# Splitting a payload between the two factors of a one-hot product, for every second column of a scatter by matmul

## The chip, the cores and the metric

The kernel runs on 1 core of one Trainium2 chip. The metric is the device time of one execution in microseconds (us). Engines are called PE (TensorE, with PEld for its weight loads), DVE (VectorE), ACT (ScalarE), POOL (GpSimd) and SP (SyncE, which here issues DMAs only). The span of a profiled execution runs from its first instruction to its last one.

## The reference

A graph of 3125 nodes with 256 features and 50000 edges (`src`, `dst`) goes through three graph convolutions, a mixture of 16 experts, a graph attention layer and a mixture of 8 experts. What bears on this change is the sum over edges, which each of the graph layers takes:

```python
msg = h[src]
agg = jax.ops.segment_sum(msg, dst, num_segments=h.shape[0])
...
edge_index = jnp.stack([src, dst])
x = x + _L0_gnn_ref(_layernorm(x, axis=-1), L0_gnn_W0, ..., src, dst)
```

The kernel does not use the order in which the edges come. It sorts them itself, by the window of 128 nodes of their source and by the group of 800 nodes of their target, into chunks of 128 slots. The stage that puts each edge into its slot is where the change lies.

## The kernel before

The 50000 edges lie in SBUF as 125 partitions by 400 columns (`EP`, `EM`). `place_edges` handles them in these steps, one after the other.

1. A chain of DVE operations over whole 125x400 tiles, lines 598 to 610, each waiting for the one ahead of it (`link`). It makes the window, the group, `power` (the bits of a power of two that encodes the source's place in its window) and `part_a` (1024 plus the target's place in its group, an integer of 11 bits).
2. 100 bucket masks (line 612) and 100 matmuls that count them (line 700), then the bases of the buckets, and two DMAs on SP's queue (line 684) that carry rows of column sums into the masks' tile. SP issues these after the loads that were handed to it as `jobs`.
3. 100 rank matmuls (line 714), each copied under its mask by DVE (line 650). Out of this comes a slot number for every edge, split into `chunk` (which of 496 chunks) and `lane` (which of 128 places in it).
4. The slot stage, lines 658 to 666 on DVE, 688 to 694 on ACT, 718 to 724 on PE. It goes over the 400 columns in 50 batches of 8. For each column DVE writes two one-hot matrices in f16. `lane_hot` (line 663, 125x128) is a plain compare of a row of numbers with the edge's lane. `chunks` (line 665, 125x496) is a compare with the edge's chunk, multiplied in the same instruction by `part_a`. ACT multiplies `lane_hot` by `power` and writes bf16 (`lane_p`, line 693). PE takes `lane_p` as weights and `chunks` as the moving matrix (line 722) and adds the product into one PSUM bank, `slot`. In the end each word of `slot` holds `power * part_a` of the one edge that lies there, and DVE takes it apart by its bits (lines 670 to 676).

`lane_hot`, `lane_p` and `chunks` have two halves, one batch each. From the third batch on, DVE and ACT wait for `used`, which PE raises at the end of each batch, so neither gets more than two batches ahead of PE. ACT waits for the column's `lane_hot` (`lane_ready`), and PE for the column's `chunks` and `lane_p` (`chunk_ready`, `scaled`). The order on each engine is that of the code, fully unrolled. After the slot stage, `count_edges` (from line 744) does something alike with other sizes: its line 776 writes one-hots of 128 elements and its line 778 plain compares of 800 elements, both in f16 with one scalar per partition.

Of the kernel before, what the change touches and what calls it, by code (L numbers as in the profile page):

```python
# [20 lines left out]
F32 = mybir.dt.float32  # L21
F16 = mybir.dt.float16
BF16 = mybir.dt.bfloat16
# [3 lines left out]
ALU = mybir.AluOpType  # L27
ACT = mybir.ActivationFunctionType
AX = mybir.AxisListType

P = 128
# [5 lines left out]
EP = 125  # L37
# [5 lines left out]
EC = -(-((EDGES + BUCKETS * P) // P) // 16) * 16  # L43
# [123 lines left out]
def room(k, at, shape, dt=F32):  # L167


    n = 1  # L170
    for d in shape:
        n *= d
    words = n if dt in (F32, I32) else -(-n // 2)
    flat = k.big[:, at:at + words]
    if dt != F32:
        flat = flat.bitcast(dt)
    flat = flat[:, 0:n]
    if len(shape) > 1:
        names = "abcd"[:len(shape)]
        flat = flat.rearrange(f"p ({' '.join(names)}) -> p {' '.join(names)}", **dict(zip(names[1:], shape[1:])))  # L180
    return flat, at + words


def phase(k, name):

    ctx = ExitStack()

    def sem(n):
        k.spent.append(k.nc.alloc_semaphore(f"{name}_{n}"))
        return k.spent[-1]  # L190

    sb = lambda n, s, d=F32: ctx.enter_context(k.nc.sbuf_tensor(f"{name}_{n}", s, d))
    return ctx, sem, sb
# [345 lines left out]
def place_edges(k, s, jobs):  # L539
# [9 lines left out]
    ctx, sem, sb = phase(k, "edges")  # L549
    with ctx:  # L550
        chain, hot_ready, totals, counted, based, col_ready, col_moved, past_ready, mapped, ranked, picked = (
            sem(n) for n in ("chain", "hot_ready", "totals", "counted", "based", "col_ready", "col_moved", "past_ready",
                             "mapped", "ranked", "picked"))
        lane_ready, scaled, chunk_ready, used, placed = (
            sem(n) for n in ("lane_ready", "scaled", "chunk_ready", "used", "placed"))
        batch = 8
        at = s.free

        def edges(dt=F32):
            nonlocal at  # L560
            here, at = s.edges(k, at, dt)
            return here

        def wide(shape, dt=F32):
            nonlocal at
            here, at = room(k, at, shape, dt)
            return here
# [6 lines left out]
        col_i, col_j = wide([EM], I32)[0:BUCKETS, :], wide([EM], I32)[0:BUCKETS, :]  # L574
        col = wide([2, EM], F16)[0:BUCKETS]
        past = wide([EC])[0:BUCKETS, :]
        lane_hot, lane_p = wide([2, batch, P], F16)[0:EP], wide([2, batch, P], BF16)[0:EP]
        assert at <= E0 * 2048
        chunks = room(k, 0, [2, batch, EC], F16)[0][0:EP]
        small = sb("small", [P, 8])  # L580
        count_i, region = sb("count_i", [P, 1], I32), sb("region", [1, EC], I32)
        coef = sb("coef", [P, P])
# [7 lines left out]
        slot = ps[:, 7, 0:EC]  # L590
# [5 lines left out]
        def _(dve):  # L596
            link = Chain(dve, chain)
# [7 lines left out]
                link(dve.scalar_tensor_tensor(group, dst_f, float(g * GROUP), group, ALU.is_ge, ALU.add))  # L605
            link(dve.scalar_tensor_tensor(part_a, group, -float(GROUP), dst_f, ALU.mult, ALU.add))
            link(dve.tensor_scalar(part_a, part_a, float(MANTISSA), None, ALU.add))
            link(dve.scalar_tensor_tensor(key, win, float(GROUPS), group, ALU.mult, ALU.add))
            for a in (*acc, zero):
                link(dve.memset(a, 0.0))  # L610
# [43 lines left out]
            link(dve.tensor_scalar(int_b, int_a, 7, None, ALU.logical_shift_right))  # L654
            link(dve.tensor_copy(chunk, int_b))
            link(dve.tensor_scalar(int_b, int_a, 127, None, ALU.bitwise_and))
            link(dve.tensor_copy(lane, int_b))
            for n in range(batches):
                if n >= 2:
                    dve.wait_ge(used, n - 1)  # L660
                for r in range(batch):
                    one = slice(n * batch + r, n * batch + r + 1)
                    dve.tensor_scalar(lane_hot[:, n % 2, r, :], k.iota_h[0:EP, 0:P], lane[:, one], None,  # L663
                                      ALU.is_equal).then_inc(lane_ready, 1)
                    dve.tensor_scalar(chunks[:, n % 2, r, :], k.iota_h[0:EP, 0:EC], chunk[:, one], part_a[:, one],  # L665
                                      ALU.is_equal, ALU.mult).then_inc(chunk_ready, 1)
            dve.wait_ge(placed, 1)
            number, low = k.dst_local[:, 0:EC], k.dst_slot[:]
            bits = s.number[:].bitcast(I32)
# [16 lines left out]
        @block.scalar  # L686
        def _(act):
            for n in range(batches):
                if n >= 2:
                    act.wait_ge(used, n - 1)  # L690
                for r in range(batch):
                    act.wait_ge(lane_ready, n * batch + r + 1)
                    act.activation(lane_p[:, n % 2, r, :], lane_hot[:, n % 2, r, :], ACT.Copy,  # L693
                                   scale=power[:, n * batch + r:n * batch + r + 1].bitcast(F32)).then_inc(scaled, 1)

        @block.tensor
        def _(pe):
            for b in range(BUCKETS):
                pe.wait_ge(hot_ready, b + 1)
                last = pe.matmul(sum_t, k.column[0:EP, BUCKETS - 1 - b:2 * BUCKETS - 1 - b], s.hot[0:EP, b, :],  # L700
                                 start=(b == 0), stop=(b == BUCKETS - 1))
            last.then_inc(totals, 1)
            pe.wait_ge(counted, 1)
            pe.matmul(base_ps, k.before[B, B], count, start=True, stop=True)
            pe.matmul(ends_ps, k.upto[B, B], count, start=True, stop=True).then_inc(based, 1)
            pe.wait_ge(past_ready, 1)
            pe.matmul(owner_ps, k.ones[B, 0:1], past, start=True, stop=True)
            pe.matmul(group_ps, coef[B, :], past, start=True, stop=True)
            pe.matmul(row_ps, ends, k.ident[B, B], start=True, stop=True).then_inc(mapped, 1)
            pe.wait_ge(col_moved, 32)  # L710
            for b in range(BUCKETS):
                if b >= 2:
                    pe.wait_ge(picked, b - 1)
                pe.matmul(ranks[b % 2], k.upto_x[0:EP + 2, 0:EP], s.hot[0:EP + 2, b, :], start=True,
                          stop=True).then_inc(ranked, 1)
            pe.wait_ge(picked, BUCKETS)
            pe.matmul(slot, k.zero_h[:, 0:P], k.iota_h[:, 0:EC], start=True, stop=False, skip_group_check=True)
            for n in range(EM):
                h, r = n // batch % 2, n % batch
                pe.wait_ge(chunk_ready, n + 1)  # L720
                pe.wait_ge(scaled, n + 1)
                last = pe.matmul(slot, lane_p[:, h, r, :], chunks[:, h, r, :], start=False, stop=False, skip_group_check=True)  # L722
                if r == batch - 1:
                    last.then_inc(used, 1)
            pe.matmul(slot, k.zero_h[:, 0:P], k.iota_h[:, 0:EC], start=False, stop=True, skip_group_check=True).then_inc(placed, 1)
# [1509 lines left out]
```

## Time and profile before

| | us |
|---|---|
| median of 3 runs | 2826.44 (2825.83 to 2826.97) |
| the profiled execution, its own time | 2825.04 |
| span of the profiled execution | 2823.0 |
| slot stage, first `lane_hot` (113.59) to the read of `slot` (306.85) | 193.26 |
| DVE chain of step 1 and the fills behind it, from 6.67 to the first mask at 13.55 | 6.88 |

The profiled execution is 1.4 us faster than the median, and 2.0 us of its time lie outside its span. The kernel consists of many stages with barriers between them. The shares of busy time over the whole span (PE 79%, DVE 60%, ACT 27%) therefore tell little of one stage, and each stage has to be read by itself. The profile's chain of work that ended last reaches back over only about the last hundredth of the span, all in the final stage, so it doesn't cover the slot stage either.

In the rows, a duration is the time from an instruction's start to its end. Instructions of one engine overlap: the next one may start before the last has ended. What an instruction costs its engine in a row of such instructions is the distance from its start to the next start, which is called its pitch here.

### The profile page before, as it was taken

The page shows a single profiled execution, that of the slowest core. Times are in us where ns is not written, and L with a number is a line of the kernel's source. Part 1 is how long each engine was busy: PE and PEld are TensorE (multiplying, and loading weights), DVE is VectorE, ACT ScalarE, POOL GpSimd, SP SyncE. Part 2 cuts the span into 40 slices and gives each one's busy share as a digit, 9 for nine tenths or more (in the row PEclk, how much of TensorE's full clock was granted, in tenths as well). Part 3 has the DMA queues.
Part 4 walks back from the last instruction along what each step waited for, and adds up shares of the span by engine and source line. Part 5 has one row for each costly group of instructions (what it writes and reads, how often), then busy time and mean ns, then how long its engine had stood idle before and what let it go on. Part 6 is the DMA issues. An engine that isn't in the chain of part 4 may idle for free. (4 is left out here: it accounts for less than half of the span.)

```text
span 2823.0 us, 48043 instructions
## 1 busy us (share of the span) xinstructions
PE 2242.1 (79%) x13787; PEld 1706.2 (60%) x13788; DVE 1692.0 (60%) x5152; ACT 757.4 (27%) x1991; POOL 1114.2 (39%) x1135
## 2 busy tenths in 40 slices
PE   6877788848999999899619998167888888138997
PEld 3211333326887888788619995156766666138993
DVE  7999999964333232222473435857777777873335
ACT  0388677522111111000222323021111110132331
POOL 0000000003770773476025551157777775214550
PEclk7699999968999999999659997578878787559996
DMA  3000122133343342433342223041111111002224
GB/s 76 1 1 1 45 94 95 62 108 88 99 120 103 91 126 71 116 106 83 116 176 68 72 69 117 3 151 30 30 29 30 29 30 21 28 19 66 67 69 147
DMA packets 230513, 201.21 MB, mean 71 GB/s; under 512 B 57898, under 2 KB 203390, under 8 KB 230360
## 3 DMA queue, kind: packets, MB, share of 16 engines
q1 hardware_dynamic: 158664, 131.01, 15.0%
q0 software_dynamic: 38816, 48.30, 7.2%
q10 hardware_dynamic: 32880, 19.99, 2.2%
q8 instruction: 79, 1.29, 0.2%
q14 instruction: 74, 0.61, 0.1%
HBM read 136.81 MB, written 61.88 MB: 70 GB/s over the span
## 5 line engine op out<-in xcount | busy, mean ns | idle before, releaser
L1166 PE MATMUL ps<-big 128*128 128x256 bf16 (+1 forms) x5625 | 636.7, 274 | 19.7 <-DMA big<-convs_held 19.7
L1166 PEld LDWEIGHTS ps<-big 128*128 128x128 f16 x5625 | 550.9, 98 | 94.5 <-DMA big<-convs_held 20.5
L1984 POOL DMA_INDIRECT gat_sum_msg<-gat_table,gat_sum_idx x416 | 392.9, 944 | 197.6 <-issue 124.6
L1118 POOL DMA_INDIRECT order_packed<-edges,order_at x416 | 398.2, 957 | 142.6 <-issue 137.9
L2018 PE MATMUL ps<-big,gat_sum_hot 128*128 128x260 f32 x832 | 264.8, 473 | 82.1 <-DVE big L2074 82.1
L2018 PEld LDWEIGHTS ps<-big,gat_sum_hot 128*128 128x128 f32 x832 | 181.0, 234 | 146.7 <-DVE big L2074 118.1
L806 PE MATMUL ps<-big 128*128 128x400 f16 x992 | 210.9, 338 | 35.3 <-DVE big L776 21.8
L1727 PEld LDWEIGHTS ps<-moe_experts_x_t,moe_experts_w 128*128 128x128 f32 x1920 | 228.6, 196 | 4.8 <-issue 1.8
L1727 PE MATMUL ps<-moe_experts_x_t,moe_experts_w 128*128 128x128 f32 x1920 | 229.1, 279 | 1.0 <-DVE moe_experts_x_t L1679 1.0
L963 POOL IOTA regroup_slot<- 128x416 f32 x1 | 0.5, 482 | 576.4 <-POOLq L868 576.4
L1738 PE MATMUL ps<-big,moe_experts_hid_t 128*128 x960 | 217.8, 380 | 3.3 <-ACT moe_experts_hid_t L1665 3.3
L2074 DVE TENSOR_TENSOR big<-big,ps 128x260 f32 x416 | 176.8, 425 | 70.7 <-PE ps L2018 34.4
L778 DVE TENSOR_SCALAR big<-iota_h,slots_number 128x800 f16<-128x800 f16 x496 | 214.3, 432 | 0.0
L1665 ACT ACTIVATE moe_experts_hid_t<-ps,moe_b_t 128x128 f32<-128x128 f32 x480 | 136.2, 369 | 285.7 <-PE ps L1727 285.3
L1649 POOL DMA_INDIRECT y_table<-moe_experts_y,moe_target x120 | 126.3, 1053 | 188.7 <-DVE moe_experts_y L1700 169.0
L693 ACT ACTIVATE big<-big 125x128 bf16<-125x128 f16 x400 | 160.6, 401 | 137.6 <-DVE big L663 106.0
L1738 PEld LDWEIGHTS ps<-big,moe_experts_hid_t 128*128 128x128 f32 x960 | 178.1, 190 | 26.2 <-issue 4.7
L806 PEld LDWEIGHTS ps<-big 128*128 128x128 f16 x992 | 95.2, 96 | 151.3 <-issue 110.6
L1683 DVE COPY moe_experts_w<-big 128x1024 f32 x124 | 92.2, 744 | 157.5 <-PE ps L1727 157.5
L722 PE MATMUL ps<-big 125*128 125x496 f16 x400 | 149.3, 376 | 45.3 <-ACT big L693 10.6
L665 DVE TENSOR_SCALAR big<-iota_h,big 125x496 f16<-125x496 f16 x400 | 175.9, 440 | 0.0
L1306 DVE SCALAR_TENSOR_TENSOR convs_v<-ps,deg_in,conv_b 128x256 f32<-128x256 f32 x75 | 36.3, 484 | 217.7 <-PE ps L1166 216.6
(380 smaller groups left out, 3147.3 us busy)
## 6 DMA issues: line engine op xcount, KB each, us to landing
big<-counts SPq DMA_DIRECT2D x120, 480.0 KB, 5.5
counts<-big SPq DMA_DIRECT2D x100, 200.0 KB, 1.9
big<-in_L_ffn_w SPq DMA_DIRECT2D x8, 2048.0 KB, 13.6
pieces<-big ACTq DMA_DIRECT2D x75, 192.0 KB, 2.4
big<-in_L_ffn_W SPq DMA_DIRECT2D x4, 2048.0 KB, 17.2
big<-y_table SPq DMA_DIRECT2D x28, 256.0 KB, 7.2
order_packed<-edges,order_at POOLq DMA_INDIRECT x416
gat_sum_msg<-gat_table,gat_sum_idx POOLq DMA_INDIRECT x416, 2.4
```

The costliest lines, as they stand in the source:

```text
L665: dve.tensor_scalar(chunks[:, n % 2, r, :], k.iota_h[0:EP, 0:EC], chunk[:, one], part_a[:, one], ALU.is_equal, ALU.mult).then_inc(chunk_re ...
L693: act.activation(lane_p[:, n % 2, r, :], lane_hot[:, n % 2, r, :], ACT.Copy, scale=power[:, n * batch + r:n * batch + r + 1].bitcast(F32)) ...
L722: last = pe.matmul(slot, lane_p[:, h, r, :], chunks[:, h, r, :], start=False, stop=False, skip_group_check=True)
L778: dve.tensor_scalar(numbers[:, n % (2 * batch), 0:GROUP], k.iota_h[:, 0:GROUP], s.number[:, n:n + 1], None, ALU.is_equal).then_inc(number_ ...
L806: last = pe.matmul(flat[:, bass.ds(here[n % batch] + j * 512, width)], rows[:, n // batch % 2, n % batch, :], numbers[:, n % (2 * batch), ...
L1118: pool.indirect_dma_start(out=slots.packed[:, c:c + 1], out_offset=None, in_=edges[:, :], in_offset=bass.IndirectOffsetOnAxis(ap=slots.at[ ...
L1166: last = pe.matmul(sums[u % 2][:, 0:width], adj[:, jj % 2, w, i * P:(i + 1) * P], part[:, n % 2, q, w, 0:width], start=(w == 0 and q == 0) ...
L1727: last = pe.matmul(ps[:, 4 + r % 2, f * P:(f + 1) * P], w1[:, r % 2, h * FF + f * P:h * FF + (f + 1) * P], x_t[:, r % 2, h * P:(h + 1) * P ...
L1738: last = pe.matmul(ps[:, 6 + r % 2, 0:D], hid_t[:, r % 2, f * P:(f + 1) * P], w2[:, :, f * D:(f + 1) * D], start=(f == 0), stop=(f == KF - 1))
L1984: pool.indirect_dma_start(out=msg[:, g, c, :], out_offset=None, in_=table[:, :], in_offset=bass.IndirectOffsetOnAxis(ap=idx[:, g, c:c + 1] ...
L2018: pe.matmul(sums[c], hot[:, g, c, :], val[:, g % 2, c, :], start=True, stop=True).then_inc(summed, 1)
L2074: dve.tensor_tensor(here, here, sums[c], ALU.add).then_inc(added, 1)
```

## The change

`part_a` has 11 bits. In every second column (kind "d" in `kinds = "dndndndn"`, r = 0, 2, 4, 6 of each batch) it is no longer multiplied into `chunks`. It is split once for all columns into `head` (`part_a` without its lowest three bits) and `rest` (those three bits), both multiplied by `power`. In such a column ACT scales `lane_hot` twice, by `head` and by `rest`, into `lane_p` and a new tile `lane_l`; the chunk one-hot is a plain compare; and PE adds two products, one with each. The other columns (kind "n") stay as they were. The split costs six whole-tile DVE operations in the chain of step 1.

```diff
+        kinds = "dndndndn"
+        hots = [r for r in range(batch) if kinds[r] != "g"]
+        scalings = [sum(2 if x == "d" else x == "n" for x in kinds[:r + 1]) for r in range(batch)]
...
+            link(dve.tensor_copy(int_b, part_a))
+            link(dve.tensor_scalar(int_a, int_b, 7, None, ALU.bitwise_and))
+            link(dve.tensor_copy(rest, int_a))
+            link(dve.tensor_tensor(head, part_a, rest, ALU.subtract))
+            link(dve.tensor_tensor(head, head, power.bitcast(F32), ALU.mult))
+            link(dve.tensor_tensor(rest, rest, power.bitcast(F32), ALU.mult))
...
-            link(dve.tensor_copy(lane, int_b))
+            dve.tensor_copy(lane, int_b).then_inc(located, 1)
+            dve.wait_ge(located, 1)
...
-                    dve.tensor_scalar(chunks[:, n % 2, r, :], k.iota_h[0:EP, 0:EC], chunk[:, one], part_a[:, one],
-                                      ALU.is_equal, ALU.mult).then_inc(chunk_ready, 1)
+                    if kinds[r] == "d":
+                        made = dve.tensor_scalar(chunks[:, n % 2, r, :], k.iota_h[0:EP, 0:EC], chunk[:, one], None,
+                                                 ALU.is_equal)
+                    else:
+                        made = dve.tensor_scalar(chunks[:, n % 2, r, :], k.iota_h[0:EP, 0:EC], chunk[:, one], part_a[:, one],
+                                                 ALU.is_equal, ALU.mult)
+                    made.then_inc(chunk_ready, 1)
...
+                    if kinds[r] == "d":
+                        act.activation(lane_p[:, n % 2, r, :], hot, ACT.Copy, scale=head[:, one]).then_inc(scaled, 1)
+                        act.activation(lane_l[:, n % 2, r, :], hot, ACT.Copy, scale=rest[:, one]).then_inc(scaled, 1)
+                    else:
+                        act.activation(lane_p[:, n % 2, r, :], hot, ACT.Copy, scale=power[:, one].bitcast(F32)).then_inc(scaled, 1)
...
+                if kinds[r] == "d":
+                    pe.matmul(slot, lane_l[:, h, r, :], chunks[:, h, r, :], start=False, stop=False, skip_group_check=True)
                 last = pe.matmul(slot, lane_p[:, h, r, :], chunks[:, h, r, :], start=False, stop=False, skip_group_check=True)
```

The code is unrolled, so what stands on each engine can be listed. On DVE, in the chain of step 1, before (line 607 is the last operation that makes `part_a`):

```order
L603 TENSOR_SCALAR big<-big 125x400
L605 SCALAR_TENSOR_TENSOR big<-big 125x400 x2
L606 SCALAR_TENSOR_TENSOR big<-big 125x400
L607 TENSOR_SCALAR big<-big 125x400
L608 SCALAR_TENSOR_TENSOR big<-big 125x400
L610 MEMSET big 125x400 x2
```

and in the changed kernel, whose line 613 is the old line 607 and whose line 620 is the old line 608:

```order
L612 SCALAR_TENSOR_TENSOR big<-big 125x400
L613 TENSOR_SCALAR big<-big 125x400
L614 CAST big<-big 125x400
L615 TENSOR_SCALAR big<-big 125x400
L616 CAST big<-big 125x400
L617 TENSOR_TENSOR big<-big 125x400
L618 TENSOR_TENSOR big<-big 125x400
L619 TENSOR_TENSOR big<-big 125x400
L620 SCALAR_TENSOR_TENSOR big<-big 125x400
L622 MEMSET big 125x400 x2
```

Six operations stand newly between the making of `part_a` and the key; nothing else moved there.

On ACT, in the slot stage, with the semaphores that each waits for, before (16 columns, then the first columns of later batches):

```order
3 L693 ACTIVATE big<-big 125x128 [waits edges_lane_ready] x16
4 L693 ACTIVATE big<-big 125x128 [waits edges_lane_ready,edges_used]
5 L693 ACTIVATE big<-big 125x128 [waits edges_lane_ready] x7
6 L693 ACTIVATE big<-big 125x128 [waits edges_lane_ready,edges_used]
7 L693 ACTIVATE big<-big 125x128 [waits edges_lane_ready] x7
```

and in the changed kernel, one batch and the start of the next (line 714 writes `lane_p` from `head`, line 715 `lane_l` from `rest`, line 717 is the old line 693):

```order
27 L714 ACTIVATE big<-big 125x128 [waits edges_lane_ready,edges_used]
28 L715 ACTIVATE big<-big 125x128
29 L717 ACTIVATE big<-big 125x128 [waits edges_lane_ready]
30 L714 ACTIVATE big<-big 125x128 [waits edges_lane_ready]
31 L715 ACTIVATE big<-big 125x128
32 L717 ACTIVATE big<-big 125x128 [waits edges_lane_ready]
33 L714 ACTIVATE big<-big 125x128 [waits edges_lane_ready]
34 L715 ACTIVATE big<-big 125x128
35 L717 ACTIVATE big<-big 125x128 [waits edges_lane_ready]
36 L714 ACTIVATE big<-big 125x128 [waits edges_lane_ready]
37 L715 ACTIVATE big<-big 125x128
38 L717 ACTIVATE big<-big 125x128 [waits edges_lane_ready]
```

Where ACT had 8 operations for a batch it has 12 now; line 715 waits for nothing of its own.

## Rows read from the trace of the kernel before

**Rows 1.** Part 1 of the page: busy time, share of the span, count

```profile
PE 2242.1 (79%) x13787; PEld 1706.2 (60%) x13788; DVE 1692.0 (60%) x5152; ACT 757.4 (27%) x1991; POOL 1114.2 (39%) x1135
```

**Rows 2.** Busy time by stretch: us, busy (count) by engine, granted clock, DMA

```profile
13.55:31.00 17.45, 17.13 (x88) 12.36 (x89) 17.45 (x101) 0.00 (x0) 0.00 (x0) 1.00 1.00 163
57.00:113.59 56.59, 48.08 (x85) 15.07 (x84) 50.37 (x91) 0.00 (x0) 0.00 (x0) 0.50 0.00 0
113.59:306.85 193.26, 149.50 (x401) 38.34 (x401) 192.38 (x800) 160.59 (x400) 0.00 (x0) 0.98 0.00 1
```

**Rows 3.** Waits in 113.59 to 306.85: us in total, times, longest

```profile
PEld ps L722 <- DVE big L665: 156.5, 400, 2.9
ACT big L693 <- DVE big L663: 106.0, 1, 106.0
PE ps L722 <- ACT big L693: 10.6, 49, 2.4
```

**Rows 4.** Timeline in the slot stage: start, duration, engine, line

```profile
200.09 0.28 DVE L663 TENSOR_SCALAR big<-iota_h,big 125x128 f16<-125x128 f16 x1
200.25 0.44 DVE L665 TENSOR_SCALAR big<-iota_h,big 125x496 f16<-125x496 f16 x1
200.44 0.10 PEld L722 LDWEIGHTS ps<-big 125*128 125x128 bf16 x1 [0.38 <-DVE big L665]
200.57 0.28 DVE L663 TENSOR_SCALAR big<-iota_h,big 125x128 f16<-125x128 f16 x1
```

**Rows 5.** Line 693: duration ns min/median/max, first and last start us

```profile
L693 ACT ACTIVATE big<-big x400: 401/401/404, 113.9 to 305.7; 125x128 bf16<-125x128 f16 x134
```

**Rows 6.** Timeline of DVE in `count_edges`

```profile
311.60 0.25 DVE L776 TENSOR_SCALAR big<-iota_h,slots_row 128x128 f16<-128x128 f16 x1
311.76 0.43 DVE L778 TENSOR_SCALAR big<-iota_h,slots_number 128x800 f16<-128x800 f16 x1
312.10 0.25 DVE L776 TENSOR_SCALAR big<-iota_h,slots_row 128x128 f16<-128x128 f16 x1
```

**Rows 7.** Timeline of ACT in the first expert sort, then line 484's durations

```profile
1447.53 1.57 ACT L484 ACTIVATE moe_sort_both<-moe_sort_lane_hot,moe_part_a 128x128 f16<-128x128 f16 x5 [32.83 <-DVE moe_sort_lane_hot L459]
1452.54 0.69 ACT L484 ACTIVATE moe_sort_both<-moe_sort_lane_hot,moe_part_a 128x128 f16<-128x128 f16 x2 [0.93 <-DVE moe_sort_lane_hot L459]
...
L484 ACT ACTIVATE moe_sort_both<-moe_sort_lane_hot,moe_part_a x100: 384/386/403, 1447.5 to 2540.0; 128x128 f16<-128x128 f16 x100
```

**Rows 8.** Timeline of ACT in the convolutions, both with a semaphore wait

```profile
641.92 0.39 ACT L1201 CAST big<-convs_rest 128x256 bf16<-128x256 f32 x1
642.22 0.36 ACT L1196 CAST big<-ps 128x256 bf16<-128x256 f32 x1
```

**Rows 9.** Timeline of PE, 19 matmuls of 400 columns, then durations of two lines

```profile
29.82 3.38 PE L700 MATMUL ps<-big,column 125*100 125x400 f16 x19
...
L700 PE MATMUL ps<-big,column x100: 332/333/572, 13.9 to 32.9; 125*100 125x400 f16 x100
L722 PE MATMUL ps<-big x400: 368/370/574, 114.4 to 306.2; 125*128 125x496 f16 x134
```

**Rows 10.** Timeline of DVE in the chain of step 1

```profile
10.30 0.57 DVE L606 SCALAR_TENSOR_TENSOR big<-big 125x400 f32<-125x400 f32 x1
10.91 0.37 DVE L607 TENSOR_SCALAR big<-big 125x400 f32<-125x400 f32 x1
11.32 0.58 DVE L608 SCALAR_TENSOR_TENSOR big<-big 125x400 f16<-125x400 f32 x1
```

**Rows 11.** Timeline, the last load on SP's queue and the DMAs of line 684

```profile
28.98 3.07 SPq L1521 DMA_DIRECT2D moe_b_sb<-in_L_ffn_b  x1
...
38.41 1.83 SPq L684 DMA_DIRECT2D big<-big  x2
```

**Rows 12.** Timeline at the end of the slot stage

```profile
305.32 0.33 DVE L663 TENSOR_SCALAR big<-iota_h,big 125x128 f16<-125x128 f16 x1
305.48 0.49 DVE L665 TENSOR_SCALAR big<-iota_h,big 125x496 f16<-125x496 f16 x1
306.20 0.10 PEld L722 LDWEIGHTS ps<-big 125*128 125x128 bf16 x1 [0.39 <-DVE big L665]
306.85 0.68 DVE L670 COPY slots_number<-ps 128x496 f32<-128x496 f32 x1 [0.88 <-PE ps L725]
```

More of the change, by code:

```diff
@@ L553, in place_edges @@
                              "mapped", "ranked", "picked"))
-        lane_ready, scaled, chunk_ready, used, placed = (
-            sem(n) for n in ("lane_ready", "scaled", "chunk_ready", "used", "placed"))
+        located, lane_ready, scaled, chunk_ready, used, placed = (
+            sem(n) for n in ("located", "lane_ready", "scaled", "chunk_ready", "used", "placed"))
         batch = 8
+        kinds = "dndndndn"
+        hots = [r for r in range(batch) if kinds[r] != "g"]
+        scalings = [sum(2 if x == "d" else x == "n" for x in kinds[:r + 1]) for r in range(batch)]
         at = s.free
@@ L576, in place_edges @@
         past = wide([EC])[0:BUCKETS, :]
+        head, rest = edges(), edges()
         lane_hot, lane_p = wide([2, batch, P], F16)[0:EP], wide([2, batch, P], BF16)[0:EP]
         assert at <= E0 * 2048
-        chunks = room(k, 0, [2, batch, EC], F16)[0][0:EP]
+        chunks, after = room(k, 0, [2, batch, EC], F16)
+        lane_l = room(k, after, [2, batch, P], BF16)[0][0:EP]
+        chunks = chunks[0:EP]
         small = sb("small", [P, 8])
@@ L662, in _ @@
                     one = slice(n * batch + r, n * batch + r + 1)
-                    dve.tensor_scalar(lane_hot[:, n % 2, r, :], k.iota_h[0:EP, 0:P], lane[:, one], None,
-                                      ALU.is_equal).then_inc(lane_ready, 1)
-                    dve.tensor_scalar(chunks[:, n % 2, r, :], k.iota_h[0:EP, 0:EC], chunk[:, one], part_a[:, one],
-                                      ALU.is_equal, ALU.mult).then_inc(chunk_ready, 1)
+                    if kinds[r] != "g":
+                        dve.tensor_scalar(lane_hot[:, n % 2, r, :], k.iota_h[0:EP, 0:P], lane[:, one], None,
+                                          ALU.is_equal).then_inc(lane_ready, 1)
+                    if kinds[r] == "d":
[5 more added lines that the diff above has]
+                    made.then_inc(chunk_ready, 1)
             dve.wait_ge(placed, 1)
@@ L690, in _ @@
                     act.wait_ge(used, n - 1)
[L691 to L694, printed above, removed]
+                for i, r in enumerate(hots):
+                    one, hot = slice(n * batch + r, n * batch + r + 1), lane_hot[:, n % 2, r, :]
+                    act.wait_ge(lane_ready, n * len(hots) + i + 1)
+                    if kinds[r] == "d":
[3 more added lines that the diff above has]
+                        act.activation(lane_p[:, n % 2, r, :], hot, ACT.Copy, scale=power[:, one].bitcast(F32)).then_inc(scaled, 1)
         @block.tensor
@@ L718, in _ @@
             for n in range(EM):
-                h, r = n // batch % 2, n % batch
+                b, h, r = n // batch, n // batch % 2, n % batch
                 pe.wait_ge(chunk_ready, n + 1)
-                pe.wait_ge(scaled, n + 1)
+                pe.wait_ge(scaled, b * scalings[-1] + scalings[r])
+                if kinds[r] == "d":
+                    pe.matmul(slot, lane_l[:, h, r, :], chunks[:, h, r, :], start=False, stop=False, skip_group_check=True)
                 last = pe.matmul(slot, lane_p[:, h, r, :], chunks[:, h, r, :], start=False, stop=False, skip_group_check=True)
```

## The prediction

> **What bounds the kernel now.** Start with part 1 of the page [rows 1] and see that it doesn't answer the question: PE is the busiest engine over the span, but the change touches one stage. So the next view is the busy time by stretch [rows 2]. Its row for the slot stage, 193.26 us long, shows DVE busy for 192.38, ACT for 160.59 and PE for 149.50. Durations overlap, so this alone doesn't prove that DVE is the bound. The waits of the stage do [rows 3]. PE's weight load waited 400 times, once for each column, for DVE's line 665 (156.5 us in all), and DVE doesn't appear as a waiter at all, so the look-ahead of two batches (`used`) never holds it. ACT is released by DVE too: it starts every 0.48 us though one of its operations takes only 0.401 [rows 5]. The pace is therefore DVE's, and the timeline gives it [rows 4]: line 663 starts at 200.09, line 665 at 200.25, the next 663 at 200.57. The 128-element compare has a pitch of 0.16 us and the 496-element compare-and-multiply one of 0.32, together 0.48 a column. From the first start at 113.59 to the last at 305.32 [rows 2, 12] there are 399 steps: 191.73 / 399 = 0.4805, the same.
>
> **The chunk one-hot, cheaper on DVE.** The trace has no plain compare of 496 elements with one scalar per partition, but it has that instruction at 128 and at 800 elements, in `count_edges` [rows 6]. Line 776 (128) starts at 311.60, line 778 (800) at 311.76, the next 776 at 312.10: pitches of 0.16 and 0.34. A line through both gives (0.34 - 0.16) / 672 = 0.268 ns an element, and at 496 elements 0.16 + 368 x 0.268 ns = 0.259 us. The compare-and-multiply takes 0.32 [rows 4], so a d column saves 0.06 us of DVE and there are 200 of them: **-12.0 us** if DVE remains the bound. DVE's pace is then 0.96 - 0.06 = 0.90 us for a pair of columns, and the stage needs 200 x 0.90 = 180 us and a tail instead of 192. The bounds of this price: 0.16, the pitch of the 128-element compare, from below, and the 0.32 it has today from above.
>
> **The second scaling, on ACT.** ACT now has three operations in each pair, and this is what decides. Its duration is 0.401 us [rows 5], and three durations are 1.203, more than DVE's 0.90. But a duration isn't a pitch. In the stage of before ACT always waits for DVE, so no row there shows its pitch. The expert sort does: line 484 is the same operation (a Copy of 128 f16 elements scaled by one number per partition), and ACT issues five in a row [rows 7]. Five end 1.57 us after the first start, and one takes 0.386, so the pitch is (1.57 - 0.386) / 4 = 0.296. The pair in [rows 7] splits that: the first after an idle moment has 0.69 - 0.386 = 0.304, the following three (1.57 - 0.386 - 0.304) / 3 = 0.293. A pair of columns then costs ACT 0.304 + 2 x 0.293 = 0.890, with 0.01 to spare against 0.900. That is 99% of DVE's pace, so ACT is very nearly a second bound but doesn't set the pace. What line 484 lacks is a semaphore wait in the middle of the row, and the changed ACT has one on two of its three operations. In the convolutions line 1196 carries a wait and still starts 0.30 after line 1201, which takes 0.39 [rows 8]: it starts ahead of the other's end by 0.09, just as line 484 does (0.386 - 0.293). I take from this that a wait that is already satisfied costs nothing here. The bounds of ACT's pitch: 0.293 and 0.401.
>
> A rule is worth weighing here. The Trainium skill ("VectorE: DVE Perf Modes", the section on the TRN2 errata) says that operations which read SBUF pay a fixed latency each and advises tiles of at least 512 elements, which speaks against putting 200 more 128-element operations on ACT. The trace agrees that small ones are dear, but the sum above already has the price in its pitch. The same section gives 58 cycles and a quarter cycle an element for a 16-bit single-source operation of DVE. As an estimate, that is 0.19 us for the plain compare, where the rows give 0.26, and by it the DVE saving would be 26 us instead of 12 if ACT could keep up.
>
> **The second product, on PE.** 200 matmuls and 200 weight loads more. In [rows 9] 19 matmuls of 400 columns take 3.38 us at the full clock and one takes 0.333, so the pitch is (3.38 - 0.333) / 18 = 0.169, or 0.21 scaled to 496 columns. Three of them in a pair are 0.63 us, beside 0.90 of DVE. At the start the clock is on its lower level, 0.50 of 2.4 GHz, because PE was in the rank stage there [rows 2]. The 0.98 of the slot stage says that this lasts about (1 - 0.98) / 0.5 x 193 = 8 us. Three matmuls then cost some 1.26 us a pair, 0.36 more than DVE's pace. That is 9 pairs, so PE falls behind by at most 3.2 us. The look-ahead of DVE is two batches, 16 columns or 7.2 us, and covers it; without this cover it would cost those 3.2 us. PE: nothing.
>
> **The split, in the chain.** Six DVE operations on 125x400 tiles. The plain ones (two casts and a bit operation) are priced like line 607: from 10.91 to 11.32, 0.41. The two-input ones are priced like line 606: from 10.30 to 10.91, 0.61 [rows 10]. Sum: 3 x 0.41 + 3 x 0.61 = **+3.1 us**. Does anything hide it? PE and ACT wait for DVE in this part. The one queue that could absorb it is SP's: the two DMAs of line 684 are issued behind the loads. But the last load is over at 32.05 and they are issued at 38.41 [rows 11], so they follow DVE and slip with it. All of it is paid. The semaphore `located` takes the place of a link of the chain, one wait for one wait: nothing.
>
> **The tail.** Of the last pair ACT's third operation begins about 0.6 us after its first, where before it began one column (0.48) after. As lane_hot of the n column follows 0.42 behind that of the d column, ACT ends some 0.18 us later against DVE: **+0.2 us**.
>
> **Sum.** -12.0 + 3.1 + 0.2 = -8.7 us. Against the profiled execution: 2825.04 - 8.7 = 2816.3. The median of the runs lies 1.4 above it, and the forecast goes by the median: 2826.44 - 8.7 = 2817.7 us. Nothing later in the kernel changes: `count_edges` begins with the same data, only earlier, and PE's clock is at its upper level there either way but for the gap between the stages.
>
> **Rivals.**
>
> *ACT becomes the bound and the kernel gets slower.* If each ACT operation must have ended before one with a wait may start, the pitch goes to 0.401 and a pair to 1.203: 200 x 1.203 = 240.6 against 192.2, +48.4, and with +3.1 the time is 2878. For it: two of a pair's three operations carry a wait, and no row shows this very mix. Against it: [rows 8]. The point from which ACT decides is a mean pitch of 0.30, and the point from which the whole change loses is (192.2 - 3.3) / 600 = 0.315.
>
> *ACT is the bound by a little.* A mean pitch of 0.31 to 0.325, for instance because the 0.304 of a start after idling applies to every operation with a wait, and a little more is lost at each batch's start. At 0.320 a pair is 0.96, the stage is as long as before, and only the +3.1 stays: 2829.7. At 0.305 it is 0.915 and the gain shrinks to 5.7.
>
> *The plain compare isn't cheaper.* The rows give a price for the compare at two lengths and none for the multiplication by itself. If the 0.32 of line 665 came from its length and not from its second step, DVE's pace would stay, and the result is +3.1 + 0.2: 2829.7. A rule of the Trainium skill bears on this ("VectorE: DVE Perf Modes", the section on the mode with four elements a cycle): the slices beside those of the first operation take the second one, by which the multiplication would be free and the change would save DVE nothing. Against it stands that 800 elements take 0.34 in [rows 6] and 496 take 0.32 in [rows 4].
>
> *The compare is much cheaper.* Then ACT's 0.890 is the floor: the stage is 178, the gain 14.2 - 3.3 = 10.9 and the time 2815.5; with 0.293 throughout, 2813.8.
>
> *PE becomes the bound.* Only if its clock stays on the lower level: 200 x 1.26 = 252, +60, 2889. The clock rises today with a third less work for PE.
>
> **How the numbers follow.** Forecast (DVE sets 0.90 a pair) 0.61; compare much cheaper 0.07; ACT bound by a little 0.13; compare not cheaper 0.06; ACT bound throughout 0.10; PE bound 0.03. About 0.2% (5.7 us) is what a measurement of this kernel can tell from no change. Faster by more than that: 0.61 + 0.07 = 0.68. Within it: 0.13 + 0.06 = 0.19. Slower: 0.13. The range runs from the floor that ACT sets, less a microsecond, 2812.5, up to 2830, which takes in the two cases at 2829.7; the slower cases at 2878 and 2889 (0.13) are left out.
>
> **What the profile of the changed kernel would show.** DVE: starts 0.16, 0.26, 0.16, 0.32 apart in a pair. ACT: busy nearly without a gap, three starts about 0.30 apart. PE's weight load of an n column then waits for ACT and no longer for DVE, since ACT's third operation comes about 0.17 late. The slot stage lasts about 181.5 us instead of 193.3, and the first mask starts at 16.6 instead of 13.55. If ACT's starts are 0.40 apart, or if DVE shows waits for `used`, the forecast is wrong by the first two rivals. If the plain compare has a pitch of 0.32, it is wrong by the third.

## The result, and the profile after

| | before | after |
|---|---|---|
| median of 7 runs, us | 2825.83 | 2818.12 |
| range, us | 2823.7 to 2828.29 | 2817.35 to 2819.3 |
| profiled execution, its own time, us | 2825.04 | 2819.3 |
| slot stage in the profile, us | 193.26 | 181.8 |

The ratio is 0.9974, with a 95% interval from 0.9962 to 0.9985: 7.7 us faster, where 8.7 had been forecast. The forecast time was 2817.7, the measured one is 2818.12.

First the busy time of the slot stage by stretch, in the changed kernel: start and end of the stretch, its length in us, then busy time (count) of PE, PEld, DVE, ACT and POOL, then the granted clock, and last the DMA share and GB/s.

```profile
115.98:122.00 6.02, 4.92 (x13) 1.72 (x14) 6.02 (x28) 5.76 (x20) 0.00 (x0) 0.50 0.00 0
...
126.00:297.75 171.75, 150.07 (x573) 42.62 (x571) 170.59 (x756) 170.61 (x568) 0.00 (x0) 1.00 0.00 1
115.98:297.75 181.77, 159.00 (x601) 46.09 (x601) 180.60 (x800) 180.37 (x600) 0.00 (x0) 0.98 0.00 1
```

Beside [rows 2], the stage is 11.5 us shorter, DVE is still busy throughout, and ACT, which had a sixth of the stage free, is now busy for 180.37 of 181.77 us. Two engines now fill the stage. These numbers alone can't tell which of them sets the pace. The timeline can. It shows one pair of columns, a d column (line 680) and an n column (line 683); columns are start, duration, engine, line.

```profile
199.95 0.39 ACT L717 ACTIVATE big<-big 125x128 bf16<-125x128 f16 x1
200.07 0.35 DVE L680 TENSOR_SCALAR big<-iota_h,big 125x496 f16<-125x496 f16 x1
...
200.19 0.37 PE L746 MATMUL ps<-big 125*128 125x496 f16 x1 [0.17 <-ACT big L715]
...
200.25 0.39 ACT L714 ACTIVATE big<-big 125x128 bf16<-125x128 f16 x1
200.33 0.26 DVE L677 TENSOR_SCALAR big<-iota_h,big 125x128 f16<-125x128 f16 x1
...
200.45 0.10 PEld L747 LDWEIGHTS ps<-big 125*128 125x128 bf16 x1 [0.17 <-DVE big L680]
200.49 0.41 DVE L683 TENSOR_SCALAR big<-iota_h,big 125x496 f16<-125x496 f16 x1
200.54 0.39 ACT L715 ACTIVATE big<-big 125x128 bf16<-125x128 f16 x1
200.81 0.25 DVE L677 TENSOR_SCALAR big<-iota_h,big 125x128 f16<-125x128 f16 x1
200.83 0.38 ACT L717 ACTIVATE big<-big 125x128 bf16<-125x128 f16 x1
200.97 0.35 DVE L680 TENSOR_SCALAR big<-iota_h,big 125x496 f16<-125x496 f16 x1
201.04 0.10 PEld L746 LDWEIGHTS ps<-big 125*128 125x128 bf16 x1 [0.49 <-DVE big L683]
...
201.12 0.38 ACT L714 ACTIVATE big<-big 125x128 bf16<-125x128 f16 x1
```

DVE's starts are 200.07, 200.33, 200.49, 200.81 and 200.97. The plain compare has a pitch of 0.26, the lane compare 0.16, the compare-and-multiply 0.32, and the pair takes 0.90. That is the forecast to the hundredth. ACT's starts are 200.25, 200.54, 200.83 and 201.12, so its pitch is 0.29 with a wait on two of the three, 0.87 a pair. That is less than DVE's 0.90, so ACT catches up with DVE, has to wait for a lane compare now and then, and doesn't set the pace.

The rows also show a trap. The weight load of line 746 needs `chunks` of line 680 and ACT's line 715, and its row names DVE's line 683, which it doesn't need at all. Line 715 started at 200.54 and lasted 0.39, so it ended at 200.93, and the weight load begins at 201.04. It is ACT that PE follows in the d columns: in the 180 of them from the 21st on, the load begins 0.112 to 0.114 us after line 715 has ended. The n columns are no different: line 717 of 199.95 ended at 200.34, and the weight load that needs it stands at 200.45. The row names what ended near the time, not always the true releaser.

The same holds for the kernel before, where the view put all 400 weight loads down to DVE's line 665 [rows 3]. The last line 665 of the stage ended at 305.97 [rows 12], and the last of these three ACT operations in a row ended at 306.09:

```profile
304.72 1.37 ACT L693 ACTIVATE big<-big 125x128 bf16<-125x128 f16 x3
```

The weight load begins at 306.20, which is again 0.11 later. In 370 columns (all from the 31st on) the distance from ACT's end to the load is 0.112 to 0.115 us, while the distance from the end of line 665 lies anywhere from 0.229 to 0.296. So PE followed ACT before the change too. ACT in turn followed DVE's lane compare, and DVE waited for nothing, so that DVE set the pace remains.

The waits of the stretch from 110 to 300, with the total, the number and the longest of each:

```profile
PEld ps L746 <- DVE big L683: 100.1, 191, 3.2
PEld ps L747 <- DVE big L680: 16.4, 99, 0.3
...
PE ps L746 <- ACT big L715: 7.5, 43, 0.2
...
DVE slots_number L689 <- PE ps L750: 1.2, 1, 1.2
```

No line of DVE in the slot loop (677 to 683) waited for PE, so PE's slow start at the lower clock (the first stretch above, granted 0.50) stayed inside the look-ahead. The chain ahead of it, on DVE:

```profile
10.76 0.37 DVE L613 TENSOR_SCALAR big<-big 125x400 f32<-125x400 f32 x1
11.16 0.37 DVE L614 CAST big<-big 125x400 int32<-125x400 f32 x1
...
12.37 0.58 DVE L617 TENSOR_TENSOR big<-big 125x400 f32<-125x400 f32 x1
...
14.19 0.58 DVE L620 SCALAR_TENSOR_TENSOR big<-big 125x400 f16<-125x400 f32 x1
```

From 11.16 to 14.19 are 3.03 us for the split; 3.1 had been forecast.

The parts that changed add up to more than the measured difference. The chain started 0.16 us earlier and took 3.04 longer, the masks and ranks took 0.5 less and the slot stage 11.5 less, together -9.1 us. The medians differ by 7.7 and the profiled executions by 5.7. The spans differ by 5.4, so 3.7 us came back behind the slot stage, where the code is the same. In the twelve profiled executions of this study, one of each kernel, the time from the read of `slot` to the end is between 2515.8 and 2519.8 us, without any order by what was changed; it is 2516.1 in the profile before and 2519.8 in the profile after. Half of the 3.7 us is in one place, the last combine, where ACT issues ten loads of `y_table` before its first copy. Before, and then after:

```profile
2772.76 5.17 ACTq L1767 DMA_DIRECT2D big<-y_table  x10
2777.97 0.57 ACT L1801 COPY moe_combine_cw_t<-ps 8x128 f32<-8x128 f32 x3 [14.46 <-issue]
```

```profile
2765.51 6.96 ACTq L1792 DMA_DIRECT2D big<-y_table  x10
2772.52 0.57 ACT L1826 COPY moe_combine_cw_t<-ps 8x128 f32<-8x128 f32 x3 [16.25 <-issue]
```

The same ten issues took 5.17 us and 6.96 us, 1.8 us that no line of the change touches. Where the other 1.9 us lie stays open.

### The profile page after: what moved, and what is told of

Same layout as the page of the kernel before. It is cut to its first block and busy times, and to the rows that moved or that the text cites. A ratio compares the mean times of both kernels' runs of the same rounds, so it can differ in the third digit from the quotient of the medians.

```text
span 2817.5 us, 48649 instructions
## 1 busy us (share of the span) xinstructions
PE 2244.6 (80%) x13987; PEld 1708.7 (61%) x13988; DVE 1681.5 (60%) x5158; ACT 777.0 (28%) x2191; POOL 1115.0 (40%) x1135
## 5 line engine op out<-in xcount | busy, mean ns | idle before, releaser
L803 DVE TENSOR_SCALAR big<-iota_h,slots_number 128x800 f16<-128x800 f16 x496 | 205.7, 415 | 0.0
L1977 ACT COPY big<-ps 128x512 f32<-128x512 f32 x104 | 57.4, 588 | 346.9 <-PE ps L2026 346.9
L2035 PEld LDWEIGHTS ps<-big 128*128 128x128 f32 x832 | 123.7, 231 | 32.1 <-issue 29.8
L1664 POOL DMA_INDIRECT moe_experts_rows<-xn_table,moe_slot x124 | 121.3, 978 | 45.2 <-issue 36.9
```

The source lines that it names most:

```text
L803: dve.tensor_scalar(numbers[:, n % (2 * batch), 0:GROUP], k.iota_h[:, 0:GROUP], s.number[:, n:n + 1], None, ALU.is_equal).then_inc(number_ ...
L2035: last = pe.matmul(left[:, c * HEADS:(c + 1) * HEADS], hot_t[:, g % 2, c, :], rows[:, bass.ds(windows[c], 1), HD + HEADS:GW], start=True, ...
```

## Experiments

**The split alone.** What remains if no column uses it?

```diff
-        kinds = "dndndndn"
+        kinds = "nnnnnnnn"
```

> The split of part_a is still made (six DVE operations in the chain), but no column uses it: all 400 columns are of kind n, as before the change. My theory, in which the whole gain comes from DVE's cheaper compare and the split is paid in full: the first mask starts 3.0 us later against the chain's start than before (9.9 us after it instead of 6.9), the slot stage lasts 193.3 us as before, and the kernel is 3 us slower than before. Rival, in which part of the split is hidden behind the loads that SP issues in that time: the rank stage starts less than 3 us later and the kernel is 0 to 2 us slower.

Measured: median 2829.77 against 2826.17, ratio 1.0014 (1.0005 to 1.0023), 3.6 us slower (1.4 to 6.5 by the interval). Durations (ns, min/median/max), then first and last start of the masks (line 624), the lane compares and the read of `slot`:

```profile
L624 DVE TENSOR_SCALAR big<-big x100: 257/259/265, 16.7 to 33.8; 125x400 f16<-125x400 f16 x100
...
L677 DVE TENSOR_SCALAR big<-iota_h,big x400: 246/257/259, 116.2 to 308.3; 125x128 f16<-125x128 f16 x134
...
L689 DVE COPY slots_number<-ps x1: 674/674/674, 309.8 to 309.8; 128x496 f32<-128x496 f32 x1
```

The slot stage is 309.8 - 116.2 = 193.6 us, within 0.3 of what it was before, and the first mask starts 9.9 us after the chain's start instead of 6.9. Nothing hides the split, and all of the gain is in the d columns.

**The split in a wait.** Line 639 of the kernel before, line 651 of the changed one, waits 4.28 us for PE. The six operations are moved ahead of this wait.

```diff
-            link(dve.tensor_copy(int_b, part_a))
...
-            link(dve.tensor_tensor(rest, rest, power.bitcast(F32), ALU.mult))
...
+            link(dve.tensor_copy(int_b, part_a))
...
+            link(dve.tensor_tensor(rest, rest, power.bitcast(F32), ALU.mult))
             dve.wait_ge(mapped, 1)
```

> The changed kernel, with the six operations of the split moved from the first chain to the place where DVE waits 4.3 us for PE's matmuls of line 709 (ahead of the wait for mapped). My theory: they need 3.05 us and fit into that wait, so the first mask starts 6.9 us after the chain's start again, DVE's wait for mapped shrinks from 4.3 to about 1.2 us, the slot stage stays at 181.8 us, and the kernel is 3 us faster than the changed one and about 11 us faster than before. Rival: the first rank matmul waits for DMA, not for DVE, and what DVE does behind the gap is late, so only a part of the 3 us comes back.

Measured: median 2816.05, ratio 0.9967 (0.9956 to 0.9978), 10.1 us faster than before. In its timeline:

```profile
37.48 0.47 DVE L642 TENSOR_SCALAR big<-iota_f,edges_small 100x496 f32<-100x496 f32 x1
37.87 0.36 DVE L644 CAST big<-big 125x400 int32<-125x400 f32 x1
...
40.30 0.57 DVE L649 TENSOR_TENSOR big<-big 125x400 f32<-125x400 f32 x1
42.31 0.66 DVE L651 TENSOR_SCALAR slots_owner<-ps 1x496 int32<-1x496 f32 x1 [1.44 <-PE ps L732]
```

The operations run from 37.87 to 40.87, and the wait that follows is still 1.44 us long. They cost nothing there. The chain is back to 6.9 us, and the slot stage is 181.8. Of the 3 us that the stages gained, 2.1 show in the medians, whose intervals of some 0.1% each don't separate the two numbers.

**Half as many d columns.**

```diff
-        kinds = "dndndndn"
+        kinds = "dnnndnnn"
```

> The changed kernel with 2 columns of kind d in each batch of 8 instead of 4. My theory, DVE sets the pace: a batch takes 2 x 0.42 + 6 x 0.48 = 3.72 us, the slot stage 50 x 3.72 + 1.5 = 187.5 us, and the kernel is 6.1 - 3.0 = 3 us faster than before. Rival, ACT's extra operations already cost something wherever they stand: the stage is longer than 188 us.

Measured: median 2823.63, ratio 0.9992 (0.9982 to 1.0001), 2.5 us faster, which doesn't stand clear of no change. The stage is what can be read:

```profile
L677 DVE TENSOR_SCALAR big<-iota_h,big x400: 235/239/254, 116.4 to 302.5; 125x128 f16<-125x128 f16 x134
...
L689 DVE COPY slots_number<-ps x1: 675/675/675, 304.0 to 304.0; 128x496 f32<-128x496 f32 x1
```

The slot stage lasts 187.5 us (304.0 - 116.4, and 187.54 unrounded), as worked out from DVE's pitches. With 100 d columns it falls by 5.7 and with 200 by 11.5: each one saves 0.057 us.

**All columns d.**

```diff
-        kinds = "dndndndn"
+        kinds = "dddddddd"
```

> All 8 columns of a batch are of kind d. My theory, the slower of DVE (0.42 a column) and ACT (2 x 0.293 = 0.586 a column) sets the pace: ACT does, the slot stage lasts 400 x 0.586 + 1.5 = 236 us, 43 us longer than before, ACT starts every 0.293 us although half of its operations carry a wait, and DVE shows waits for used at the batches' starts. Rival, DVE remains the bound: 400 x 0.42 = 168 us. Rival, a wait costs ACT its overlap: pitch 0.40 behind each pair, 0.69 a column, 278 us.

Measured: 2871.24 in one run, 45 us slower than before. The slot stage lasts 234.9 us (expected 236).

```profile
DVE big L677 <- PE ps L747: 56.1, 47, 1.2
...
L715 ACT ACTIVATE big<-big x400: 384/401/414, 118.2 to 351.0; 125x128 bf16<-125x128 f16 x134
```

399 steps of two ACT operations from 118.2 to 351.0 are 0.583 a column and 0.292 an operation. The pitch is 0.292 by its median both from line 714 to 715, which carries no wait, and from 715 to 714, which does. A wait that is already satisfied costs ACT nothing here. Here DVE waits for `used` at 47 batches, 56.1 us in all: this is what a loop looks like once ACT sets the pace. It also settles the main rival of the prediction, which had ACT's pitch at 0.40.

**One d column more.**

```diff
-        kinds = "dndndndn"
+        kinds = "dndndndd"
```

> Five columns of kind d in each batch of 8 instead of 4 (dndndndd). My theory, with ACT as a second bound 1 to 2% behind DVE: ACT needs 13 x 0.293 = 3.81 us a batch against 3.54 of DVE, the slot stage is 50 x 3.81 + 1.7 = 192.2 us, and the whole gain of the change is gone. Rival, ACT still has room: 50 x 3.54 + 1.7 = 178.7 us.

Measured: 2826.45 in one run. The slot stage lasts 191.3 us, from the first lane compare at 117.4 to 308.7, 9.5 us longer than with four. DVE waited for `used` 37 times there, at most 0.2 us each:

```profile
DVE big L677 <- PE ps L747: 5.8, 37, 0.2
```

Four of eight is thus the best of the shares that were run (0, 2, 4, 5 and 8 of eight): fewer leave DVE's saving unused, and one more hands the stage to ACT, which loses what was gained.

**The order within a batch.**

```diff
-        kinds = "dndndndn"
+        kinds = "ddddnnnn"
```

> Four d columns and then four n columns (ddddnnnn) instead of every second one. My theory: only the sums over a batch count (DVE 3.60, ACT 3.51 us), since the look-ahead of two batches takes up that ACT falls 4 x (0.586 - 0.42) = 0.66 us behind in the first half; the slot stage is 181.8 us, and PE waits for ACT in the d columns. Rival, alternation matters: ACT's lag reaches DVE by way of used, the stage is 3 us or more longer.

Measured: 2817.92 in one run, slot stage 181.65 us. Alternation isn't needed. ACT falls behind in the first half of a batch and the look-ahead takes that up. Only the sums over a batch count.

**What the multiplication costs.** The d columns multiply by a constant in the same instruction.

```diff
-                        made = dve.tensor_scalar(chunks[:, n % 2, r, :], k.iota_h[0:EP, 0:EC], chunk[:, one], None,
-                                                 ALU.is_equal)
+                        made = dve.tensor_scalar(chunks[:, n % 2, r, :], k.iota_h[0:EP, 0:EC], chunk[:, one], 1.0,
+                                                 ALU.is_equal, ALU.mult)
```

> The changed kernel, but the d columns' compare is followed in the same instruction by a multiplication with the constant 1.0 (an immediate, so nothing more is read). It tells what the 0.06 us of the compare-and-multiply are. Theory A, the second number per partition that it reads: the pitch stays 0.258 us and the slot stage 181.8 us. Theory B, the second arithmetic step: the pitch is 0.319 us again, DVE needs 0.96 a pair, and the stage is 193.3 us.

Measured: 2816.78 in one run, slot stage 181.8 us. It is theory A. The plain compare with the constant has a pitch of 0.258 us as without it, so the 0.06 us are the price of the second number per partition, and the arithmetic step itself is free.

```profile
L677 DVE TENSOR_SCALAR big<-iota_h,big x400: 251/423/603, 115.4 to 295.1; 125x128 f16<-125x128 f16 x134
L680 DVE TENSOR_SCALAR big<-iota_h,big x200: 346/517/698, 115.6 to 294.8; 125x496 f16<-125x496 f16 x100
```

These rows show as well how little a duration says. In this run the lane compare took 423 ns by its median where the changed kernel has 255, and the stage is equally long, because the starts are as far apart as there.

**POOL takes one column in eight.** With DVE and ACT both full, the idle engine is POOL. It makes `lane_p` of the last column of each batch from the numbers directly, and the split stays in the wait.

```diff
-        kinds = "dndndndn"
+        kinds = "dndndndg"
...
+            pool.wait_ge(located, 1)
+            for n in range(batches):
+                if n >= 2:
+                    pool.wait_ge(used, n - 1)
+                r = batch - 1
+                one = slice(n * batch + r, n * batch + r + 1)
+                pool.tensor_scalar(lane_p[:, n % 2, r, :], k.iota_h[0:EP, 0:P], lane[:, one], power[:, one].bitcast(F32),
+                                   ALU.is_equal, ALU.mult).then_inc(pooled, 1)
...
+                if kinds[r] == "g":
+                    pe.wait_ge(pooled, b + 1)
```

> The split in the gap, and in each batch of 8 the last column's scaled lane one-hot is made by POOL, which is idle in this stage, by one compare-and-multiply (kinds dndndndg); its DVE compare for the lane and its ACT scaling fall away. Theory A, POOL works beside the others: DVE needs 3.60 - 0.16 = 3.44 us a batch, ACT 11 x 0.293 = 3.22, the stage is 50 x 3.44 + 1.7 = 173.7 us and the kernel 8 us faster than with the split in the gap alone. Theory B, DVE's f16 operations and POOL exclude each other: each POOL operation holds DVE up for its own length, some 0.3 to 0.6 us, which is more than the 0.16 saved, and the stage is 181 to 203 us.

Measured: median 2809.7, ratio 0.9944 (0.993 to 0.9957), 16.3 us faster than before. The slot stage lasts 176.6 us, between the two theories and near A.

```profile
212.37 1.26 POOL L705 TENSOR_SCALAR big<-iota_h,big 125x128 bf16<-125x128 f16 x1 [2.22 <-PE ps L761]
212.42 0.24 DVE L677 TENSOR_SCALAR big<-iota_h,big 125x128 f16<-125x128 f16 x1
...
212.59 0.40 DVE L683 TENSOR_SCALAR big<-iota_h,big 125x496 f16<-125x496 f16 x1
...
212.90 0.29 DVE L677 TENSOR_SCALAR big<-iota_h,big 125x128 f16<-125x128 f16 x1
...
213.11 0.34 DVE L680 TENSOR_SCALAR big<-iota_h,big 125x496 f16<-125x496 f16 x1
...
213.37 0.31 DVE L677 TENSOR_SCALAR big<-iota_h,big 125x128 f16<-125x128 f16 x1
...
213.53 0.40 DVE L683 TENSOR_SCALAR big<-iota_h,big 125x496 f16<-125x496 f16 x1
```

During POOL's 1.26 us DVE starts six operations. (The profile's times of POOL are rough, those of DVE aren't.) Only the step from 212.90 to 213.11 is 0.05 longer than the usual 0.16. Theory B had put a POOL operation at 0.3 to 0.6 us; it took more than twice that and still held DVE up far less. Added up from its starts, DVE lost 2.7 us in the stage to 50 POOL operations, 0.055 us each, and all of it falls within POOL operations.

**POOL takes two in eight, with four and with five d columns.**

```diff
-        kinds = "dndndndg"
+        kinds = "dndgdndg"
```

> The split in the gap, and POOL makes the scaled lane one-hot of two columns in each batch of 8 (dndgdndg). In the run with one such column POOL's operation lasted 1.24 us and the slot stage was 176.6 us, 2.8 us more than DVE's pitches sum to, or 0.06 us for each POOL operation. My theory, that this small loss is the whole price: DVE needs 4 x 0.42 + 2 x 0.48 + 2 x 0.32 = 3.28 us a batch and loses 2 x 0.06, the stage is 50 x 3.40 + 2.2 = 172 us, and the kernel is 4.5 us faster than with one POOL column, near 2805. Rival: the waits for POOL, whose operation begins only when PE frees the buffer, reach PE and through used DVE, and the stage doesn't get shorter than 176 us.

Measured: median 2807.95, ratio 0.9931 (0.9917 to 0.9944), slot stage 172.9 us (172 expected). (In this run and the next POOL's loop and PE's wait go over both g columns of a batch.) The stage is 3.7 us shorter than with one POOL column, and the medians differ by 1.8. DVE's starts lose 7.2 us to 100 POOL operations here, 0.07 us each.

```diff
-        kinds = "dndgdndg"
+        kinds = "dddgdndg"
```

> As the last, but with five d columns, one n and two for POOL (dddgdndg). DVE: 5 x 0.42 + 0.48 + 2 x 0.32 = 3.22 us a batch and 0.12 lost to POOL, 3.34. ACT: 11 x 0.293 = 3.22. My theory: DVE still sets the pace, the stage is 50 x 3.34 + 2.2 = 169.2 us, 3 us shorter than with four d columns. Rival: with ACT at 97% of DVE, its idle moments at each batch's start make it the bound, and the stage is 171 us or more.

Measured: median 2805.22, ratio 0.9924 (0.991 to 0.9937), slot stage 173.3 us. The 169.2 us of my theory are refuted, and the stage is as long as the rival said (171 us or more), but not for the rival's reason. ACT isn't the bound. Its timeline over the end of a batch, with DVE's beside it:

```profile
201.53 0.30 DVE L677 TENSOR_SCALAR big<-iota_h,big 125x128 f16<-125x128 f16 x1
...
201.75 0.52 DVE L683 TENSOR_SCALAR big<-iota_h,big 125x496 f16<-125x496 f16 x1
...
202.20 0.24 DVE L677 TENSOR_SCALAR big<-iota_h,big 125x128 f16<-125x128 f16 x1
...
202.54 0.39 ACT L725 ACTIVATE big<-big 125x128 bf16<-125x128 f16 x1
...
202.83 0.39 ACT L726 ACTIVATE big<-big 125x128 bf16<-125x128 f16 x1
202.94 0.31 DVE L677 TENSOR_SCALAR big<-iota_h,big 125x128 f16<-125x128 f16 x1
...
203.34 0.40 ACT L725 ACTIVATE big<-big 125x128 bf16<-125x128 f16 x1
```

Within the batch ACT's starts are 0.29 apart, and at its end 0.51: ACT stands still for 0.22 us there. It waits for DVE. The lane compare of the next batch, which it needs, runs from 202.94 to 203.25, and ACT starts 0.09 later. This is so in each of the 47 batches from the fourth on (0.094 or 0.095 us from the end of the lane compare to ACT's start), while PE had freed the buffer 2.4 to 2.6 us earlier. DVE, for its part, never stood still: no step at a batch's start is longer than usual. Its batch takes 3.44 us, the 3.23 of its usual pitches and 0.21 that it loses beside POOL. In the rows the lane compare of 201.53 has a step of 0.22 instead of 0.16, and the operation of 201.75 one of 0.45 instead of 0.32. Over the stage DVE loses 10.4 us to 100 POOL operations, 0.10 us each, where my theory had taken over the 0.06 of the first POOL run. So DVE sets the pace, as the theory had it, and the term that was wrong is POOL's price, which isn't a constant: it was 0.055, 0.07 and 0.10 us in the three runs. What decides it wasn't tried.

The two stages are equally long within half a microsecond, so the 2.7 us between the two medians is not from the slot stage. Both kernels are faster than the two of this study: by 18.6 and 21.3 us than the one before, and by 10 and 13 us than the changed one. Which of the two is the better one stays open.

## Why the prediction was right, and where it was off

*DVE is the bound, and its pace goes from 0.96 to 0.90 a pair.* Right. The interpolated 0.259 for a compare that the trace of before didn't have came out as 0.258, and the stage fell by 11.5 us where 11.8 (12.0 less the tail) was forecast. One support of this step was misread: the 400 waits put down to line 665 [rows 3] were waits for ACT, as the times after the result show. What carries the step is that DVE never waited and that its pitches add up to the stage.

*ACT fits in, with 1% to spare.* That it fits is right; what it has to spare is 3%. Where ACT never pauses, all three operations take 0.292, so a pair costs 0.876 and not 0.890. A pitch of 0.30 to 0.31 stands only behind a pause. That it fits is shown from both sides: a little more for ACT (five of eight) and the stage grows by 9.5 us, and all d gives 0.292 for each operation. The step that mattered was to take ACT's price from starts in another stage [rows 7] and not from its duration [rows 5]; by the duration the change would have lost 48 us. The Trainium skill ("ScalarE: Activation LUTs", the section on what ACT_TABLE_LOAD costs) leads to the same number: 280 ns and 0.833 ns an element for an operation with one operand per partition, less 93 ns of overlap, by which an estimate for 128 elements is 294 ns. The trace agrees with 292.

*PE costs nothing, since the look-ahead covers its slow start.* Right: no wait of DVE for PE in the loop.

*The split costs 3.1 us and nothing hides it.* Right: 3.03 in the chain, and 3.6 (1.4 to 6.5) by the medians of the kernel that has only the split.

*The tail costs 0.2 us.* Right in size: the time from the last lane compare to the read of `slot` went from 1.53 to 1.75. Less of it is ACT's than was worked out. ACT's last operation ends 0.09 us later against the lane compare than before (0.86 instead of 0.77), not 0.18. The rest is PE's: its last product starts 0.155 us behind its weight load instead of 0.03, because the product of the d column is still ahead of it.

*Nothing later changes.* Right for what the code does. But the sum of the parts that changed is 9.1 us, and 7.7 was measured. The forecast had 8.7, which is inside the interval of 4.2 to 10.7 us. That forecast and median lie within half a microsecond of each other is partly luck, since what follows the slot stage differs by up to 4 us from one profiled execution to the next.

*What the profile would show.* DVE's starts came as forecast, and so did the stage (181.8 against 181.5) and the first mask (16.4 against 16.6). One step missed: PE's weight load of an n column was to wait for ACT "and no longer for DVE". It does wait for ACT, but it did so before the change too, and so does the load of the d column. The view puts most of these waits down to DVE's line 683. The times say ACT, the label doesn't, and I should have read times and not a label.

*The compare is much cheaper.* It isn't: its pitch is 0.258, and the estimate of 0.19 that the prediction weighed beside its sum is too low. In the rivals two side sums are off by less than a microsecond (0.293 throughout gives 2813.3 and not 2813.8, and the +3.1 by itself 2829.5 and not 2829.7). Neither enters the forecast.

*The rival in which the multiplication is free.* The rule of the Trainium skill that was weighed there ("VectorE: DVE Perf Modes", the four-element mode: the neighbouring slices take the second operation) is borne out by the run that multiplies by a constant. The conclusion that the change would then save nothing was wrong, because the second operation brought a second operand per partition with it, and that is what costs 0.06 us.

## What to carry to other kernels

Before work is moved from a full engine to one that looks free, take both prices from start to start in a stretch where each engine runs without a break, and add them up for a whole period of the loop; here 0.87 against 0.90 decided, and one more column in eight lost everything. A small preparation that a change brings along has a price of its own: look for a wait on its engine that is longer than it, and put it there. Where a view names what an instruction waited for, compare its start with the end of each thing that it needs; the constant distance tells the true one. A time that lands in a rival's range doesn't yet speak for the rival: ask which engine never waited. When a fused instruction is dear, find out by a constant whether the arithmetic or the operand costs.

## What the runs showed of the hardware

DVE's compare of 125x496 in f16 has a pitch of 258 ns with one number per partition, 258 with one and a constant multiplication behind it, and 319 with two. The second number per partition costs 60 ns, and a constant in its place costs nothing.

The durations of DVE's operations drift from run to run, and within a run, by 170 ns and more at an unchanged pitch (255 against 423 ns for the lane compare). ACT's stayed between 384 and 414 ns in the runs whose rows are shown.

PE's weight loads begin 0.11 us after the end of the ACT operation that they need (0.112 to 0.115 in 370 loads of the kernel before).

A POOL operation of 1.24 us beside DVE's 16-bit compares held DVE up by 0.055 us with one such operation in a batch, and by 0.07 and 0.10 us with two. The Trainium skill ("SBUF — State Buffer", the section on the two separate sides) describes the port pair that both share as a lock held for the whole of an operation, for DVE operations in a mode that uses both ports. If the compares are in such a mode, each POOL operation would by this rule have cost DVE some 1.2 us and the stage 60 us, as an estimate from POOL's own time in the trace. The run shows 2.7 us for 50 of them, and six DVE operations begun within one of POOL's, and here the measurement decides. Why the lock doesn't bite wasn't tried.
